# Another start for layer 0, signs in place of scaled weights, and five buffers for the swapped halves of queries and keys

### Which function is being tuned?

```python
xn = layernorm(x)
x = x + attn0(xn, Wq, Wk, Wv, Wo) + ffn0(xn, w1, b1, w2, b2)
# attn0: 16 query heads, 4 key/value heads of 64; rope on q and k:
#   rot = concat([-x2, x1]); q = q * cos + rot * sin
#   linear attention with a decay mask, chunk by chunk (a mask over all earlier tokens)
# ffn0: alpha = mean(|w|, axis=1); bw = alpha * sign(w)
#   h = gelu(xn @ bw1.T + b1);  out = h @ bw2.T + b2
xn = layernorm(x)
x = x + attn1(xn, ...) + ffn1(xn, ...)   # a gated convolution from 8 poles per channel; top 2 of 8 experts
```

### What does the change do?

The first feed-forward layer multiplies by the bare signs, without a low part, in two matmuls in place of three; the scale alpha goes into the activation. In the setup block, SyncE loads the first eighth of x and the small inputs, and ScalarE issues decay, the other seven eighths and the taps' inputs. In layer 0 the taps are made after the first norm, and the weights are split after the first moments. Five head_turned buffers, one per item of a sequence, stand in place of two; the copy to head_rows waits for the cosine product and the transfers of the item two before it, no longer for its join.

```diff
@@ layer0_loads, setup_block, layer0_block's buffers @@
-    w["bw1T"] = flat[0][:, at:at + HID]
...
+    w["s_x_first"], w["s_decay"] = (ctx.enter_context(nc.semaphore(n)) for n in ("s_x_first_loaded", "s_decay_loaded"))
...
@@ setup_block, SyncE @@
-            for q in range(8):
-                a = q * TILES // 8
-                sp.dma_start(w["x1"][:, a:a + TILES // 8, :], xr[:, a:a + TILES // 8, :]).then_inc(w["s_x"], 16)
-                if q == 0:
-                    for dst, src in w["layer0_loads"]:
-                        sp.dma_start(dst, src).then_inc(w["s_weights"], 16)
-                if q == 1:
-                    for dst, src in w["tap_loads"]:
-                        sp.dma_start(dst, src).then_inc(w["s_taps"], 16)
+            sp.dma_start(w["x1"][:, 0:TILES // 8, :], xr[:, 0:TILES // 8, :]).then_inc(w["s_x_first"], 16)
+            for dst, src in w["layer0_loads"]:
+                sp.dma_start(dst, src).then_inc(w["s_weights"], 16)
@@ setup_block, ScalarE, after the first two exponentials @@
+            act.wait_ge(s_exp, 2)
+            act.dma_start(w["decay"], d["decay"]).then_inc(w["s_decay"], 16)
+            for q in range(1, 8):
+                a = q * TILES // 8
+                act.dma_start(w["x1"][:, a:a + TILES // 8, :], xr[:, a:a + TILES // 8, :]).then_inc(w["s_x"], 16)
+            for dst, src in w["tap_loads"]:
+                act.dma_start(dst, src).then_inc(w["s_taps"], 16)
             act.wait_ge(s_areal, 1)
...
-            nc.scalar.activation(w["bw1T"], pt[0][:], ACT.Copy).then_inc(s_cp, 1)
+            nc.scalar.activation(w["sign1T"][:], pt[0][:], ACT.Copy).then_inc(s_cp, 1)
@@ setup_block, VectorE: signs @@
-                step(v.tensor_tensor(ta[:], ta[:], tb[:], ALU.subtract))
-                for c in range(HB):
-                    a = alpha[:, c:c + 1] if m == 0 else alpha[:, HB:HB + 1]
-                    q = slice(c * P, (c + 1) * P)
-                    step(v.scalar_tensor_tensor(tb[:, q], ta[:, q], a, src[:, q], ALU.mult, ALU.subtract))
-                v.tensor_tensor(bw[:, m, :], tb[:], src, ALU.add).then_inc(s_bw, 1)
+                if m == 0:
+                    v.tensor_tensor(bw[:, m, :], ta[:], tb[:], ALU.subtract).then_inc(s_bw, 1)
+                else:
+                    step(v.tensor_tensor(ta[:], ta[:], tb[:], ALU.subtract))
+                    step(v.scalar_tensor_tensor(tb[:], ta[:], alpha[:, HB:HB + 1], src, ALU.mult, ALU.subtract))
+                    v.tensor_tensor(bw[:, m, :], tb[:], src, ALU.add).then_inc(s_bw, 1)
@@ layer0_block @@
-        rot = [sb(f"head_turned{i}", [P, 2, S]) for i in range(2)]
+        rot = [sb(f"head_turned{i}", [P, 2, S]) for i in range(ITEMS)]
-        turned = [sem(f"item_turned{i}") for i in range(2)]
+        turned = [sem(f"item_turned{i}") for i in range(ITEMS)]
+        def landed(b):
+            return 64 * b + 64
-            def turn(item, at):
+            def turn(item, k, at):
                 sp.wait_ge(item_copied, item + 1)
                 for to, start in ((0, 32), (32, 0), (64, 96), (96, 64)):
-                    sp.dma_start(rot[at][to:to + 32], raw[at][start:start + 32]).then_inc(turned[at], 16)
+                    sp.dma_start(rot[k][to:to + 32], raw[at][start:start + 32]).then_inc(turned[k], 16)
@@ GpSimd: the wait for the tap loads and the eleven tap steps become prepare_taps(), called after the first norm @@
                 if nxt:
                     wait_apart(pool, (s_c, 1), (agg1, b + 2), (xn_ready, b + 1))
                     norm(0, b + 2, ve1, pw1, rs1)
+                if isinstance(b, int) and b == -1:
+                    prepare_taps()
@@ TensorE, first_layer @@
-                    last = product(bank[:, c * S:(c + 1) * S], bw1h[:, rows], bw1l[:, rows], xnTh[par][:], xnTl[par][:])
+                    out = bank[:, c * S:(c + 1) * S]
+                    t.matmul(out, sign1T[:, rows], xnTh[par][:], start=True, stop=False)
+                    last = t.matmul(out, sign1T[:, rows], xnTl[par][:], start=False, stop=True)
@@ ScalarE @@
-            def copy_item(item, at):
+            def copy_item(item, b, k, at):
                 act.wait_ge(item_done, item + 1)
-                reach(act, item_ready, item - 1)
+                reach(act, cos_done, item - 1)
+                reach(act, turned[k - 2], landed(b if k > 1 else b - 1))
                 a.activation(raw[at][:].rearrange("p j t -> p (j t)"), bank_q[:], ACT.Copy).then_inc(item_copied, 1)
...
-                            last = a.activation(gh[:, k, :], (m1, m0)[half][:, c * S:(c + 1) * S], ACT.Gelu, bias=b1[:, k:k + 1])
+                            last = a.activation(gh[:, k, :], (m1, m0)[half][:, c * S:(c + 1) * S], ACT.Gelu, bias=b1[:, k:k + 1],
+                                                scale=alpha[:, k:k + 1])
@@ VectorE: the splits into high and low parts become split_weights(), without (w["bw1T"], bw1h, bw1l) @@
-            def join(item, at, dst, half_count):
-                dve.wait_ge(turned[at], half_count)
-                v.tensor_tensor(rot[at][:], rot[at][:], rope_s[:].unsqueeze(1).to_broadcast([P, 2, S]), ALU.mult).then_inc(sin_done, 1)
+            def join(item, b, k, dst):
+                dve.wait_ge(turned[k], landed(b))
+                v.tensor_tensor(rot[k][:], rot[k][:], rope_s[:].unsqueeze(1).to_broadcast([P, 2, S]), ALU.mult).then_inc(sin_done, 1)
                 dve.wait_ge(cos_done, item + 1)
                 dve.wait_ge(sin_done, item + 1)
-                v.tensor_tensor(dst[:], dst[:], rot[at][:], ALU.add).then_inc(item_ready, 1)
+                v.tensor_tensor(dst[:], dst[:], rot[k][:], ALU.add).then_inc(item_ready, 1)
...
                 if nxt:
-                    moments(0, b + 1, (s_x, 128), ((rs1, b + 1), (agg1, b + 1)), st1, b + 2, agg1)
+                    x_there = (w["s_x_first"], 16) if isinstance(b, int) and b < 3 else (s_x, 112)
+                    moments(0, b + 1, x_there, ((rs1, b + 1), (agg1, b + 1)), st1, b + 2, agg1)
+                if isinstance(b, int) and b == -1:
+                    split_weights()
+                if isinstance(b, int) and b == 0:
+                    dve.wait_ge(w["s_decay"], 16)
```

More of the change, by code:

```diff
@@ L44 @@
 QUARTERS = 4
+ITEMS = 1 + QUARTERS
 EPS_LN, EPS_RMS = 1e-5, 1e-6
@@ L98, in layer0_loads @@
     wv = flat[0][:, at:at + NKV * HD]
-    at += NKV * HD
-    w["bw1T"] = flat[0][:, at:at + HID]
     w["wtap"] = flat[1][:, 0:TAPS * CH].rearrange("p (k h) -> p k h", k=TAPS)
@@ L116, in layer0_loads @@
     w["s_weights"], w["s_x"] = (ctx.enter_context(nc.semaphore(n)) for n in ("s_weights", "s_x_loaded"))
+    w["s_x_first"], w["s_decay"] = (ctx.enter_context(nc.semaphore(n)) for n in ("s_x_first_loaded", "s_decay_loaded"))
+    w["decay"] = decay[:]
     w["s_taps"] = ctx.enter_context(nc.semaphore("s_tap_loads"))
@@ L122, in layer0_loads @@
              (rope_c[:], d["rope_c"]), (rope_s[:], d["rope_s"]),
-             (decay[:], d["decay"]), (b1[:], d["ffn_b1"]),
+             (b1[:], d["ffn_b1"]),
              (b2[:], d["ffn_b2"].partition_broadcast(P)),
@@ L140, in setup_block @@
         ta, tb = sb("sign_pos", [P, HID]), sb("sign_neg", [P, HID])
-        alpha = sb("alpha", [P, HB + 1])
+        alpha = w["alpha"]
         bw = sb("bw_rows", [P, 2, HID])
@@ L196, in _ @@
             nc.scalar.activation(s4[:, 0, :], lar[:].rearrange("p c n -> p (c n)"), ACT.Exp).then_inc(s_exp, 1)
+            xr = d["x"].rearrange("b (t p) d -> p (b t) d", p=P)
+            act.wait_ge(s_exp, 2)
[5 more added lines that the diff above has]
+                act.dma_start(dst, src).then_inc(w["s_taps"], 16)
             act.wait_ge(s_areal, 1)
@@ L295, in layer0_block @@
         wq, wqh, wql, wk, wkh, wkl, wv, wvh, wvl, wo, rope_c, rope_s, decay, b1, b2, gate, rmsw, ident, flip, rownum = w["layer0"]
-        bw1h, bw1l = w["bw1h"], w["bw1l"]
+        sign1T, alpha = w["sign1T"], w["alpha"]
         loads, s_w, s_x = w["layer0_loads"], w["s_weights"], w["s_x"]
@@ L391, in body @@
                 if cur:
-                    turn(q_item(b, 2), slot_of(par, 3))
-                    turn(q_item(b, 3), slot_of(par, 4))
+                    turn(q_item(b, 2), 3, slot_of(par, 3))
+                    turn(q_item(b, 3), 4, slot_of(par, 4))
                 if nxt:
-                    turn(k_item(b + 1), slot_of(nb, 0))
-                    turn(q_item(b + 1, 0), slot_of(nb, 1))
-                    turn(q_item(b + 1, 1), slot_of(nb, 2))
+                    turn(k_item(b + 1), 0, slot_of(nb, 0))
+                    turn(q_item(b + 1, 0), 1, slot_of(nb, 1))
+                    turn(q_item(b + 1, 1), 2, slot_of(nb, 2))
                 if not prev:
@@ L429, in _, with prepare_taps @@
             g.tensor_copy(hrows[:, :, D:D + 1], rownum[:].unsqueeze(2)).then_inc(s_rows, 1)
[L431 to L442, removed]
+            def prepare_taps():
+                pool.wait_ge(w["s_taps"], 16 * len(w["tap_loads"]))
```

(55 more changed lines are left out.)

### Where does the old version spend its time?

The page is one execution under the profiler, slowest core; times in us unless marked ns, Lnnn a source line. Parts: engine busy times, 40 slices in busy tenths (PEclk is TensorE's granted clock), DMA queues, the critical chain, the costliest instruction groups (busy, mean ns, idle before and its releaser), DMA issues. The chain is left out here.

```text
span 1621.3 us, 39869 instructions
## 1 busy us (share of the span) xinstructions
PE 1464.4 (90%) x12452; PEld 1282.6 (79%) x12453; DVE 1008.3 (62%) x2288; ACT 635.3 (39%) x1413; POOL 469.7 (29%) x708
## 2 busy tenths in 40 slices
PE   0699999999999999999996999766699999999898
PEld 0588888888888888888885788644599999999787
DVE  5488787887878878788783489322244444444355
ACT  1244344443444434444342223211244444444365
POOL 2112121222212222122121067672133333333332
PEclk9999999999999999999998899899799999999999
DMA  8123332323323233232332433999611111111176
GB/s 258 41 71 78 89 91 73 88 75 88 92 73 88 75 88 91 74 88 75 88 91 80 142 113 118 314 361 303 182 49 47 48 47 46 49 46 49 36 240 177
DMA packets 180979, 175.13 MB, mean 108 GB/s; under 512 B 25687, under 2 KB 155482, under 8 KB 180698
## 3 DMA queue, kind: packets, MB, share of 16 engines
q1 hardware_dynamic: 156474, 142.80, 31.0%
q0 software_dynamic: 8448, 17.58, 3.0%
q10 hardware_dynamic: 16016, 14.23, 2.8%
HBM read 84.45 MB, written 48.12 MB: 82 GB/s over the span
## 5 line engine op out<-in xcount | busy, mean ns | idle before, releaser
L737 DVE TENSOR_TENSOR probs<-bank_s,decay 128x768 f32<-128x768 f32 x256 | 233.0, 951 | 7.2 <-PE bank_s L509 6.5
L509 PE MATMUL bank_s<-q_roped,k_roped 64*128 64x256 f32 (+1 forms) x2048 | 204.8, 340 | 14.5 <-DVE q_roped L751 14.5
L1359 POOL DMA_INDIRECT scratch_shares<-slot_result,slot_home x136 | 130.2, 957 | 297.4 <-DVE slot_home L1335 292.5
L509 PEld LDWEIGHTS bank_s<-q_roped,k_roped 64*128 64x128 f32 x2048 | 168.8, 189 | 46.3 <-issue 21.5
L521 PE MATMUL bank_av<-probs,v_rows 128*64 128x256 f32 (+1 forms) x2048 | 195.8, 334 | 0.2 <-ACT attn_outT L632 0.2
L632 ACT ACTIVATE attn_outT<-bank_av 128x512 f32<-128x512 f32 x128 | 76.7, 599 | 253.4 <-PE bank_av L521 253.4
L521 PEld LDWEIGHTS bank_av<-probs,v_rows 128*64 128x64 f32 x2048 | 127.6, 137 | 53.2 <-issue 1.4
L1338 DVE TENSOR_TENSOR slot_rowsT_low<-bank_rowsT,slot_rowsT_high 128x128 fp32r<-128x128 f32 x136 | 39.7, 292 | 208.8 <-ACT slot_rowsT_high L1314 208.8
L1310 ACT ACTIVATE silu_a<-bank_a 128x448 f32<-128x448 f32 x136 | 74.0, 544 | 220.9 <-PE bank_g L1267 220.9
L628 ACT ACTIVATE head_rows<-bank_q 128x512 f32<-128x512 f32 x160 | 95.7, 598 | 161.3 <-PE bank_q L488 139.1
L446 POOL TENSOR_SCALAR ln_var_eps<-ln_mean_var 128x2 f32<-128x2 f32 x64 | 14.3, 223 | 483.2 <-issue 269.2
(11 more groups left out here) (267 smaller groups left out, 3277.1 us busy)
## 6 DMA issues: line engine op xcount, KB each, us to landing
head_turned<-head_rows SPq DMA_DIRECT2D x640, 64.0 KB, 2.0
toeplitz<-scratch_kpad SPq DMA_DIRECT2D x24, 1024.0 KB, 10.8
scratch_slot_in<-zero_rows SPq DMA_DIRECT2D x34, 264.0 KB, 2.8
slot_rows<-scratch_slot_in SPq DMA_DIRECT2D x136, 66.0 KB, 1.8
taps_then_toeplitz<-scratch_kpad SPq DMA_DIRECT2D x8, 1024.0 KB, 11.2
expert_shares<-scratch_shares SPq DMA_DIRECT2D x32, 256.0 KB, 4.1
x<-in_x SPq DMA_DIRECT2D x8, 512.0 KB, 7.3
scratch_x2T<-x2T SPq DMA_DIRECT2D x32, 128.0 KB, 1.8
```

The lines of the kernel that those rows point to most:

```text
L509: last = t.matmul(bank_s[j][:, h, c * S:c * S + S - c * P], kf[par][r, u // 2, c * P:(c + 1) * P], qs[u][r, j, c * P:S], start=True, stop= ...
L737: v.tensor_tensor(pp[u % 2][:, j], bank_s[j][:, :, 0:SCW], decay[:, 2 * u + j], ALU.mult).then_inc(mask_ready, 1)
L1359: g.indirect_dma_start(d["shares"], bass.IndirectOffsetOnAxis(ap=home[at][:, 0:1], axis=0), orow[ring][:], None).then_inc(stored[ring], 16)
```

### What were the times without the change?

| | before |
|---|---|
| time, median of 3 | 1625.38 us (1623.97 to 1626.0) |
| profiled execution, its own time / span | 1623.25 / 1621.3 us |
| busy PE / PEld / DVE / ACT / POOL | 1464.4 / 1282.6 / 1008.3 / 635.3 / 469.7 us |
| layer 0, first projection to last logits | 49.16 to 882.18 us |
| fourth score products (L509) of sequence 0 / 31 start | 79.50 / 863.01 us |
| 300 to 325 us: PE / DVE / ACT busy of 25 us | 24.65 / 19.96 / 11.17 us |
| L751 DVE join of queries, x128: mean | 772 ns (of keys, x32: 692) |
| ACT head_rows waits for DVE q_roped L751, 60 to 860 us | 18.9 us, 31 times |
| PE bank_s waits for DVE q_roped L751 | 14.5 us, 32 times |
| granted TensorE clock, mean | 0.982 |

### What was expected?

TensorE looked like the bound (24.65 us busy of 25), but VectorE was last in the stretch before the next scores. Begin 9, loop 5 and first sequence 1 summed to 15 us saved: 1610 us, range 1599 to 1618.

### What happened to the run time?

Faster: a run takes 1.0% less time than it did.

The kernel after the change takes 1608.39 us (median of 4, 1605.26 to 1610.15) against 1625.69 us before in the same measurement (median of 4): ratio 0.9898, 95% interval 0.9884 to 0.9913, 17.3 us less. The profiled execution has a span of 1605.9 us (before 1621.3 us).

The account below looks back on a forecast made before the run.

Parts of the forecast that it names:

- The 15 us of the dropped matmuls: Layer 0's loop: four products fewer, 0.47 us per sequence, only lengthen TensorE's wait for VectorE from 0.35 to about 0.7 us.
- The buffers: Layer 0's loop: cosine product starts about 0.1 us earlier, its copy no longer waiting for the join; 31 x 0.1 = 3 us.
- Perhaps 2 us more: Layer 0's loop: perhaps 2 us more if GpSimd's sum no longer slows a join (772 ns mean against 692).
- The loop as a whole: Layer 0's 31 sequence periods: about 5 us saved, 3 us from the buffers and perhaps 2 us from the join.
- The begin: Before the first projection: tap work after the norm, moments before splits; chain about 7 us plus 2 us, 9 us saved.
- The end of the setup block: First block, ended by x's issue at 30.25, now on ScalarE: ends between 27 and 33 us, no gain on average.
- The first sequence: Layer 0's first sequence, running at half clock: one more microsecond saved.
- A slower end: Slower case, chance 0.03: GpSimd sums hit two VectorE operations per sequence, ScalarE holds first block to 40 us; 1636 us.

### Why was the prediction right, and where its steps were off?

The forecast was 1610 us (1599 to 1618), and 1608.39 us was measured. The gain has two causes of about the same size.

The first is the earlier start of layer 0: the first projection starts at 40.29 us in place of 49.16 us, since GpSimd makes the taps after the first norm. With the taps alone put back ahead of the norm, the projection came at 51.71 us and the kernel took 1617.31 us (ratio to before 0.9964, against 0.9898 with the change). The second is in the loop: ScalarE's copy of the next projected quarter no longer waits for a join, VectorE's sum of the cosine and sine products. With that wait alone put back, the distance from one sequence to the next rose from 25.06 to 25.34 us and the kernel took 1616.16 us (ratio 0.9965). The dropped matmuls gave nothing. That the total came out within 2 us of the forecast is in part luck, since several terms were off and made up for each other.

- **The 15 us of the dropped matmuls were to turn into waiting: right, and not strong enough.** They stand in the stretch in which TensorE waits for VectorE, whose chain from the residual sum (x<-bank_m,x, the end of a sequence) to the first query join of the next sequence sets the start of the scores. The wait grew from 0.35 to 0.55 us. With a third matmul put back into each group of the first feed-forward layer, the loop was not slower but faster, 24.88 us per sequence against 25.06 us. What wasn't foreseen is that the dropped matmuls also set when GpSimd adds its residual: with two matmuls that sum stands on VectorE's join, which then takes 1.05 us in place of 0.69 us; with three it starts when the join is nearly done. (Before the change, with three matmuls but later copies, it stood on the join as well, 1.04 us.) A kernel with two matmuls in which the sum waits for the join ran at 24.69 us per sequence and took 1595.31 us (ratio 0.9815). So the dropped matmuls are worth 24.88 - 24.69 = 0.19 us per sequence when the collision is gone, and cost 0.18 us with it.
- **The buffers were to bring 3 us, for the cosine product of the first query quarter would start 0.1 us earlier: right that the copy came too late, wrong in the path and in the size.** Putting only the old wait for the join back, with the five buffers kept, raised the period from 25.06 to 25.34 us: 0.28 us per sequence, 31 x 0.28 = 8.7 us. The forecast took the visible gap ahead of the cosine product; but products on VectorE follow one another every 0.60 us, before the end that the trace shows for a 0.69 us operation, so the delay is the distance of the starts, 0.81 less 0.60, or 0.21 us. The rest comes by a path that the forecast left out: the earlier copy also starts the four transfers of the swapped halves earlier. They landed 9.2 us after the residual sum before and 8.9 us after, and the sine product of that quarter started right behind them, at 9.22 us (310.59 less 301.37) and at 8.94 us. With the keys' sine product cut to 8 of 512 columns, 0.5 us less work on VectorE ahead of it, that sine product did not start earlier: VectorE waited 0.47 us for the transfers, and the loop took 25.04 us per sequence.
- **Perhaps 2 us more, if GpSimd's sum no longer slowed a join: did not happen.** The copies come earlier, but the four gelus of a sequence each take 570 ns in place of 481 ns now that their scale is a column of values. So the sum starts 9.42 us after the residual sum on VectorE, before 9.38 us, and the join's mean stays at 771 ns, before 778 ns. The Trainium skill, "ScalarE: Activation LUTs", section "What ACT_TABLE_LOAD costs", has each per-partition pointer operand add about 93 ns to an activation; the trace agrees, with 89 ns.
- **The loop as a whole:** 5 us forecast, 6.6 us measured. With two matmuls and the old wait for the join the loop takes 25.34 us against 25.27 us before, a loss of about 2 us in all; the earlier copies bring 8.7 us.
- **The begin: 9 us forecast and 8.87 us measured, of two terms that were both off.** The chain from the start of the second block, layer 0's, to the first projection got 11.9 us shorter (18.51 to 6.60 us) where 9 us were counted. The forecast counted the moments and the splits, about 7 us, and 2 us for transposes and copies. The splits are not in that chain: the moments and GpSimd's norm end at 37.58 us, 3.9 us after the block's start at 33.69 us, and ScalarE goes on from there, while VectorE, done with its splits at 37.67 us, sits idle for 2.14 us. ScalarE's xn, the transposes and the copies took 2.7 us. The end of the setup block, forecast without a change on average and between 27 and 33 us, came at 33.4 us, 3.0 us later than before: the issue of seven loads of x held ScalarE for 20.66 us, and its exponential, sines and copies came behind it. This cause is read from the timeline; no kernel put the issue back on SyncE.
- **The first sequence: 1 us forecast, 3.45 us measured.** Its matmuls start 0.21 us apart at first and 0.12 us apart later, which is the engine at 1.2 and then at 2.4 GHz; the granted clock of the profile reads 1.00 over both stretches. The faster pace came about 22.3 us after the first projection in the trace before and 13.6 us after it in the trace after, though TensorE had done the same matmuls since that projection; what set the moment is open. From its first to its fourth scores, sequence 0 took 19.97 us before and 16.52 us after; in the traces of the five edited kernels with a changed loop and in the one with the taps ahead of the norm it took 16.4 to 20.1 us (those with two matmuls 16.4 to 18.3 us). So up to 1.8 us of the 3.45 us may be spread. Another 0.5 us or so is the dropped matmuls themselves, four of which, 0.12 us apart, stood ahead of these fourth scores.
- **A slower end, with the shifted sum on two VectorE operations per sequence and the setup block held to 40 us: did not come.** The sum slowed one operation per sequence, as before, and the block ended at 33.4 us.

The stretched join goes with an overlap of two engines, and it went away (692 ns) when only GpSimd's sum was moved. In the loops of all eight traces it is the later of the two that is stretched: VectorE's join behind GpSimd's sum (1.05 us in place of 0.69 us), GpSimd's power (the norm's reciprocal root) behind VectorE's sine product (1.18 us in place of 0.69 us). Not every overlap costs time: in the kernel after the change the sine product starts 0.17 us after the power, and both take 0.69 us. The Trainium skill, "SBUF — State Buffer", section "Who interferes with whom", says that a VectorE instruction with two inputs in SBUF contends with a GpSimd instruction that reads SBUF, and that the order of issue decides who blocks. The traces agree on the order where an operation is stretched; the join, started 0.49 us before the sum's end, lost 0.36 us. That the ports are what the two share is the skill's account, and no run here shows it.

### What carries over to other kernels?

Before counting matmuls that fall away, find the stretch in which they stand and ask who ends it: here TensorE was busy 197.15 of 200 us in the loop before the change, and its dropped work alone was worth nothing. Where a copy feeds both a product and a transfer, follow both: here the transfers ended last. Where a small operation of GpSimd may fall on a VectorE operation that others wait for, tie it behind that operation with a wait; this one wait was worth more (13 us against the kernel after, by the ratios of 0.9815 and 0.9898) than all that the change did to the loop. At a kernel's begin, look for long side work queued ahead of a short step that everything waits for, and be wary of putting the issue of many large transfers ahead of compute on the same engine: here the engine was held for 20.66 us.

### What did the runs show of the hardware that was not expected?

- More TensorE work made the loop faster, 25.06 to 24.88 us per sequence with four matmuls added per sequence, by moving another engine's operation by a fraction of a microsecond.
- The issue of seven 512 KB loads held ScalarE's queue for 20.66 us. The size alone does not do it: the first 512 KB load of x, on SyncE's queue at 4.73 us, took 0.47 us to issue, and in the kernel before six in a row took 8.80 us there.
- VectorE's subtraction of 128x1024 took 1.21 us beside GpSimd's short norm steps and 1.74 us beside its tap products.
- The moment at which the matmuls' distance fell from 0.21 to 0.12 us lay between 13.6 and about 22.6 us after the first projection, over eight traces in which TensorE had the same matmuls in that stretch.
